# A graph network kernel: TensorE's products are used a round later, VectorE compares three groups ahead, and attributes times weights are formed from three bf16 parts

## What was changed

TensorE's round over a group is reordered: in round g it forms h of group g, turns `x[dst]` and `x[src]` of group g+2 (before: g+1), forms m of group g-1 (before: g, at the end of the round) and the result q of group g-2 (before: g-1). p_h gets two banks, p_q one, the node products two. ScalarE copies the looked-up counts out of PSUM for VectorE. VectorE compares three groups ahead. The gathers end 8 groups ahead of the scatters instead of 6. The attributes are loaded in batches of 8 groups, split by VectorE into three bf16 parts, stored twice to device memory and loaded back per group as 96 rows; two bf16 matmuls take the place of the float32 one.

```diff
-LEAD, SHORT = X_SRC + 2, 6
+LEAD, SHORT = X_SRC + 2, 8
...
             def load_attr(g):
                 if g >= GROUPS:
                     return
+                k, r = divmod(g, BATCH)
+                wait(sp, s_attr_out, 32 * (k + 1))
                 wait(sp, s_h_mm, g - ATTR + 1)
-                sp.dma_start(attr[g % ATTR][:], attrT[:, g * GROUP:(g + 1) * GROUP]).then_inc(s_attr[g % ATTR], 16)
+                rows = attr_dram[k, :, :, r * DE:(r + 1) * DE, :].rearrange("j i f e -> (j i) f e")
+                sp.dma_start(attr[g % ATTR][:], rows).then_inc(s_attr[g % ATTR], 16)
+
+            def store_attr(k):
+                sp.wait_ge(s_attr_split, 4 * (k + 1))
+                for j in range(2):
+                    sp.dma_start(attr_dram[k, j].rearrange("i p e -> p i e"), attr_parts[:]).then_inc(s_attr_out, 16)
...
-            for g in range(ATTR):
-                load_attr(g)
             sp.wait_ge(s_first, 1)
...
             sp.wait_ge(s_first_row, 16)
+            store_attr(0)
+            for g in range(ATTR):
+                load_attr(g)
             sp.wait_ge(s_fits_i, 1)
...
+            def m_mm(g):
                 wait(pe, s_hT, g + 1)
                 wait(pe, s_mT, g)
                 nc.tensor.matmul(p_m, w_e2[:], hT[g % 2], start=True, stop=True).then_inc(s_m_mm, 1)
...
+            def h_mm(g):
+
+                wait(pe, s_attr[g % ATTR], 16 * (g // ATTR + 1))
+                nc.tensor.matmul(p_h[g % 2], w_attr_hm[:], attr[g % ATTR][:], start=True, stop=False)
+                nc.tensor.matmul(p_h[g % 2], w_attr_l[0:PARTS, :], attr[g % ATTR][0:PARTS, :], start=False, stop=False)
+                wait(pe, s_xsT, g + 1)
+                nc.tensor.matmul(p_h[g % 2], w_src[:], xsT[g % 2], start=False, stop=False)
+                wait(pe, s_xdT, g + 1)
+                nc.tensor.matmul(p_h[g % 2], w_dst[:], xdT[g % 2], start=False, stop=True).then_inc(s_h_mm, 1)
+
+            pe.wait_ge(s_before_tile, 1)
+            for g in range(2):
+                turn_src(g)
+                turn_dst(g)
+                look_up(g)
+            for g in range(GROUPS + 2):
+                if g < GROUPS:
+                    h_mm(g)
+                turn_dst(g + 2)
+                if 1 <= g <= GROUPS:
+                    m_mm(g - 1)
+                self_mm(g, 0)
+                turn_src(g + 2)
+                if g >= 2:
+                    q_mm(g - 2)
+                self_mm(g, 1)
+                look_up(g + 2)
...
+            def split_attr(k):
+
+                wait(dve, s_attr_in, 16 * (k + 1))
+                wait(dve, s_attr_out, 32 * k)
+                V.tensor_copy(attr_parts[:, 0, :], attr_left[:]).then_inc(s_attr_split, 1)
+                dve.wait_ge(s_attr_split, 4 * k + 1)
+                V.tensor_tensor(attr_left[:], attr_left[:], attr_parts[:, 0, :], ALU.subtract).then_inc(s_attr_split, 1)
+                dve.wait_ge(s_attr_split, 4 * k + 2)
+                V.tensor_copy(attr_parts[:, 1, :], attr_left[:]).then_inc(s_attr_split, 1)
+                dve.wait_ge(s_attr_split, 4 * k + 3)
+                V.tensor_tensor(attr_parts[:, 2, :], attr_left[:], attr_parts[:, 1, :], ALU.subtract).then_inc(s_attr_split, 1)
...
             compare_edges(0)
             compare_edges(1)
             copy_xs(0)
             find_pos(0)
-            for g in range(GROUPS):
-                copy_xs(g + 1)
-                if g > 0:
-                    copy_q(g - 1)
-                find_pos(g + 1)
-                compare_edges(g + 2)
-            copy_q(GROUPS - 1)
+            copy_xs(1)
+            find_pos(1)
+            compare_edges(2)
+            for g in range(GROUPS + 2):
+                compare_edges(g + 3)
+                copy_xs(g + 2)
+                if g >= 2:
+                    copy_q(g - 2)
+                find_pos(g + 2)
+                if g % BATCH == 1 and g // BATCH + 1 < BATCHES:
+                    split_attr(g // BATCH + 1)
```

More of the change, by code:

```diff
@@ L57, in padded_edges, with gnn_kernel @@
     return (E + GROUP - 1) // GROUP * GROUP
-def gnn_kernel(nc, E, x, x_wide, xT, src_all, src_idx, dst_idx, dst_g, attrT, w1s, w1d, w1a, eb1, w2, eb2, nw1a, nb1, nw1b, nw2, nb2,
+def gnn_kernel(nc, E, x, x_wide, xT, src_all, src_idx, dst_idx, dst_g, attr_batches, w1s, w1d, w1a, eb1, w2, eb2, nw1a, nb1, nw1b, nw2, nb2,
                out):
     N = x.shape[0]
-    DE = attrT.shape[0]
+    DE = w1a.shape[0]
+    BATCHES, BATCH = attr_batches.shape[0], P // DE
+    PARTS, TWICE = 3 * DE, 6 * DE
     GROUPS = dst_g.shape[0]
@@ L87, in gnn_kernel @@
     u0_dram = nc.dram_tensor("u0_dram", (STORED, P, BLOCK), F32, kind="Internal").ap()
+    attr_dram = nc.dram_tensor("attr_dram", (BATCHES, 2, 3, P, GROUP), BF16, kind="Internal").ap()
     q_dram = nc.dram_tensor("q_dram", (P, D), F32, kind="Internal").ap()
@@ L98, in gnn_kernel @@
         bank = [psum[i // 2][:, i % 2 * BANK:(i % 2 + 1) * BANK] for i in range(8)]
-        p_src, p_dst, p_h, p_m = bank[0], bank[1], bank[2], bank[3]
-        p_q = bank[4:6]
-        p_look, p_self = bank[6][:, 0:TILES * FINE], bank[7][:, 0:HALF]
+        p_src, p_dst, p_h, p_m, p_q = bank[0], bank[1], bank[2:4], bank[4], bank[5]
+        p_self = [b[:, 0:HALF] for b in bank[6:8]]
+        p_look = bank[7][:, HALF:HALF + TILES * FINE]
         p_count, p_fit = bank[0:4], bank[6][0:1, 0:P]
@@ L105, in gnn_kernel @@
             sb(n, [P, D]) for n in ("w_src", "w_dst", "w_e2", "w_self", "w_agg", "w_out"))
-        w_attr = sb("w_attr", [DE, D])
+        w_attr_hm, w_attr_l = sb("w_attr_hm", [TWICE, D], BF16), sb("w_attr_l", [TWICE, D], BF16)
         b_e1, b_e2, b_n1 = sb("b_e1", [P, 1]), sb("b_e2", [P, 1]), sb("b_n1", [P, 1])
@@ L131, in gnn_kernel @@
         xsT, xdT, hT, mT = ([work[:, (4 + 2 * k + s) * GROUP:(5 + 2 * k + s) * GROUP] for s in range(2)] for k in range(4))
-        attr = [sb(f"attr{s}", [DE, GROUP]) for s in range(ATTR)]
+        attr = [sb(f"attr{s}", [TWICE, GROUP], BF16) for s in range(ATTR)]
+        attr_left, attr_parts = sb("attr_left", [P, GROUP]), sb("attr_parts", [P, 3, GROUP], BF16)
         is_coarseT = [sb(f"is_coarseT{s}", [P, GROUP], F16) for s in range(2)]
         same = sb("same", [P, TILES, P], F16)
+        look_in = [sb(f"look_in{s}", [P, TILES * FINE]) for s in range(2)]
         hit, look = sb("hit", [P, TILES, FINE]), sb("look", [P, TILES])
@@ L163, in gnn_kernel @@
             worst, worst_all, fits = tmp("worst", [P, 1]), tmp("worst_all", [1, 1]), tmp("fits", [1, 1])
+            w_attr, w_sum = tmp("w_attr", [TWICE, D]), tmp("w_sum", [TWICE, D])
+            w_high, w_mid = tmp("w_high", [TWICE, D], BF16), tmp("w_mid", [TWICE, D], BF16)
+            is_first, is_second = tmp("is_first", [TWICE, 1]), tmp("is_second", [TWICE, 1])
             b_high, b_mid = tmp("b_high", [P, D], BF16), tmp("b_mid", [P, D], BF16)
@@ L223, in gnn_kernel @@
         s_scattered = [sem(f"s_scattered{s}") for s in range(Q)]
+        s_attr_in, s_attr_split, s_attr_out, s_w_attr = (sem(n) for n in ("s_attr_in", "s_attr_split", "s_attr_out", "s_w_attr"))
         s_src_turned, s_dst_turned, s_pick, s_xsT, s_xdT = (
@@ L227, in gnn_kernel @@
             sem(n) for n in ("s_h_mm", "s_hT", "s_m_mm", "s_mT", "s_q_mm", "s_q"))
-        s_is_coarseT, s_in_tile, s_in_tile_row, s_look_mm, s_hit, s_look, s_pos = (
-            sem(n) for n in ("s_is_coarseT", "s_in_tile", "s_in_tile_row", "s_look_mm", "s_hit", "s_look", "s_pos"))
+        s_is_coarseT, s_in_tile, s_in_tile_row, s_look_mm, s_look_in, s_hit, s_look, s_pos = (
+            sem(n) for n in ("s_is_coarseT", "s_in_tile", "s_in_tile_row", "s_look_mm", "s_look_in", "s_hit", "s_look", "s_pos"))
         s_slots_in = [sem(f"s_slots_in{s}") for s in range(SLOTS_IN)]
@@ L293, in halves_before, with halves_by_round @@
             return sum(len(halves(self_block(j))) for j in range(i))
+        def halves_by_round(g):
+            return halves_before(min(max(g - SELF_FROM, 0), NODE_BLOCKS))
         def u0_stored(i):
@@ L378, in _ @@
             sp.dma_start(dst_i[:], dst_g.rearrange("g (t p) -> g t p", p=P)).then_inc(s_dst_i, 16)
-            for dst_sb, src_dram in ((w_src, w1s), (w_dst, w1d), (w_attr, w1a), (w_e2, w2), (w_agg, nw1b), (w_self, nw1a),
+            for dst_sb, src_dram in ((w_src, w1s), (w_dst, w1d), (w_e2, w2), (w_agg, nw1b), (w_self, nw1a),
                                      (w_out, nw2)):
                 sp.dma_start(dst_sb[:], src_dram).then_inc(s_weights, 16)
+            sp.dma_start(w_attr[:], w1a.unsqueeze(0).to_broadcast([6, DE, D])).then_inc(s_weights, 16)
+            sp.dma_start(attr_left[:], attr_batches[0]).then_inc(s_attr_in, 16)
             for dst_sb, src_dram in ((b_e1, eb1), (b_e2, eb2), (b_n1, nb1)):
@@ L389, in load_attr, with serve_attr @@
                     return
+                k, r = divmod(g, BATCH)
+                wait(sp, s_attr_out, 32 * (k + 1))
                 wait(sp, s_h_mm, g - ATTR + 1)
```

(132 more changed lines are left out.)

## The computation

```python
edge_input = concatenate([x[src], x[dst], edge_attr], axis=-1)
h = silu(edge_input @ eW1 + eb1)
m_ij = silu(h @ eW2 + eb2)
agg = segment_sum(m_ij, src, num_segments=50000)
update = silu(concatenate([x, agg], axis=-1) @ nW1 + nb1) @ nW2 + nb2
out = layernorm(x + (x + update))
```

## Baseline

| what | before |
|---|---|
| median of three runs | 1351.93 us |
| profiled execution, its own time / span | 1351.57 us / 1350.0 us |
| TensorE (PE) busy | 1146.3 us, 85% |
| VectorE (DVE) busy | 750.5 us, 56% |
| ScalarE (ACT) busy | 468.3 us, 35% |
| GpSimd (POOL) busy | 1049.2 us, 78% |
| POOL in the first 180 us | 115 gathers, 6 scatters, 0.3 us of idle released by DVE |
| POOL's last scatter starts | 1036.81 us |
| PE's last product of the edge stage starts | 1026.81 us |
| attributes times weights (L719) | 111.9 us for 98 groups |
| mean granted clock, 200 to 600 us / 700 to 900 us | 1.00 / 0.88 |
| DMA share, 90 to 200 / 200 to 310 / 700 to 900 us | 0.81 / 0.70 / 0.60 |

### One profiled run, no edit

How to read it: one execution, slowest core, us unless ns; L and a number is a source line. 1 busy time by engine, 2 the same in 40 slices (tenths; PEclk the granted TensorE clock), 3 DMA queues, 4 the chain that set the end, 5 groups by cost and what they waited for, 6 DMA issues and landing times.

```text
span 1350.0 us, 21182 instructions
## 1 busy us (share of the span) xinstructions
PE 1146.3 (85%) x6237; PEld 812.3 (60%) x6237; DVE 750.5 (56%) x2820; ACT 468.3 (35%) x846; POOL 1049.2 (78%) x1268
## 2 busy tenths in 40 slices
PE   2837999999999999996775888888895999999994
PEld 2824566666565565554443555555553998888884
DVE  8973565554555454452332443444432788888884
ACT  0002223333333333231221222222221677777774
POOL 8877777777777777777777777777775688998885
PEclk9999999999999999998887889888888899999997
DMA  9999756777677777765555566655633799999992
GB/s 325 412 412 408 216 162 187 222 228 223 207 221 213 216 211 221 217 210 177 148 179 164 160 188 188 202 179 188 180 89 107 250 410 410 409 410 410 400 410 110
DMA packets 183321, 333.48 MB, mean 247 GB/s; under 512 B 25647, under 2 KB 89695, under 8 KB 183204
## 3 DMA queue, kind: packets, MB, share of 16 engines
q1 hardware_dynamic: 136580, 211.68, 47.0%
q0 software_dynamic: 25024, 52.10, 13.1%
q10 hardware_dynamic: 21600, 68.32, 12.8%
HBM read 215.94 MB, written 116.06 MB: 246 GB/s over the span
## 4 chain that ended last, share of the span: by engine, by line
POOL 38%; PE 28%; issue 13%; DMA 12%; DVE 7%; ACT 1%; SPq 0%; POOLq 0%; ACTq 0%; DVEq 0%
POOL table L556 21%; POOL ring L508 16%; DMA ring<-table 9%; PE psum L751 7%; PE psum L677 4%; PE psum L766 3%; PE psum L721 2%; PE psum L719 2%; PE psum L733 2%; PE psum L708 2%; PE psum L723 2%; DVE work L923 2%; DMA edge_rows<-edges_dram 2%; DMA ring<-x_d,idx_src 2%; PE psum L664 1%
## 5 line engine op out<-in xcount | busy, mean ns | idle before, releaser
L508 POOL DMA_INDIRECT ring<-x_d,idx_src x391 | 408.4, 1045 | 119.1 <-issue 117.6
L556 POOL DMA_INDIRECT table<-qs,pos x391 | 387.2, 990 | 119.1 <-issue 117.6
L1001 DVE COPY work<-psum 128x512 f32<-128x512 f32 x98 | 67.8, 691 | 378.5 <-PE psum L664 367.6
L677 PEld LDWEIGHTS psum<-work,windows 128*128 128x128 f32 x980 | 172.4, 194 | 103.0 <-issue 86.9
L677 PE MATMUL psum<-work,windows 128*128 128x256 f32 (+1 forms) x980 | 191.7, 343 | 33.2 <-DVE work L1011 18.7
L751 PE MATMUL psum<-work,ring 128*128 128x80 f32 x1250 | 157.9, 281 | 32.2 <-DVE work L1066 27.6
L751 PEld LDWEIGHTS psum<-work,ring 128*128 128x128 f32 x1250 | 150.0, 196 | 41.8 <-issue 24.2
L809 ACT ACTIVATE work<-psum,b_e 128x512 f32<-128x512 f32 x98 | 67.3, 687 | 231.9 <-PE psum L723 231.9
L664 PE MATMUL psum<-ident,ring 128*128 128x128 f32 x392 | 66.0, 296 | 75.9 <-DMA ring<-x_d,idx_src 75.3
L700 PE MATMUL psum<-xT_in,w_self 128*128 128x320 f32 x314 | 123.2, 475 | 0.0
L721 PE MATMUL psum<-work,w_src 128*128 128x512 f32 x196 | 112.2, 655 | 7.9 <-DVE work L1001 7.9
(11 more groups left out here) (123 smaller groups left out, 1550.0 us busy)
## 6 DMA issues: line engine op xcount, KB each, us to landing
ring<-table SPq DMA_DIRECT2D x79, 528.0 KB, 11.2
table<-empty ACTq DMA_DIRECT2D x9, 4224.0 KB, 41.3
edge_rows<-edges_dram SPq DMA_DIRECT2D x98, 384.0 KB, 5.2
windows<-x_wide_d SPq DMA_DIRECT2D x98, 320.0 KB, 5.0
xT_in<-xT_d SPq DMA_DIRECT2D x78, 320.0 KB
out<-windows ACTq DMA_DIRECT2D x78, 320.0 KB, 6.2
u_dram<-u_out SPq DMA_DIRECT2D x64, 320.0 KB
own_x<-x_d SPq DMA_DIRECT2D x48, 320.0 KB, 8.2
```

Source lines behind the costliest of these rows:

```text
L508: pool.indirect_dma_start(rows, None, x[:, :], bass.IndirectOffsetOnAxis(ap=idx[:, g * TILES + t:g * TILES + t + 1], axis=0)).then_inc(don ...
L556: pool.indirect_dma_start(table[:, :], bass.IndirectOffsetOnAxis(ap=pos[:, g * TILES + t:g * TILES + t + 1], axis=0), q[g % Q][:, t, :], None,
L677: last = nc.tensor.matmul(p_dst[:, tiles], window[g % WINDOWS][:, j, :], pick[g % 2][:, places], start=j == 1, stop=j == 4, skip_group_che ...
```

## Measured

The edit hardly moved the run time (+0.19%).

The changed kernel takes 1353.18 us (median of 23 runs, 1351.07 to 1355.85) against 1351.08 us for the kernel before, run beside it (23 runs, 1348.35 to 1353.54). The ratio is 1.0019, 95% interval 1.0012 to 1.0026: about 2.5 us slower (1.6 to 3.5 us by the interval). The interval reaches to both sides of 0.2%. The profiled execution has a span of 1351.3 us (before 1350.0).

A forecast was written before the change was run, and what follows sets the result against it. GpSimd's 782 indirect DMAs were taken to bound the edge stage: 408.4 + 387.2 + 117.6 + 117.6 = 1030.8 us, last scatter at 1036.81 us. With the last part untouched and 0 to 2 us likely cost: 1353 us, range 1347 to 1363.

The forecast's parts named there:

- The main cause of the unchanged time: Edge stage: GpSimd's stream of 782 indirect DMAs, 1030.8 us with gaps, sets the end; a shorter TensorE round gives nothing.
- TensorE's share of 85%: Whole span: TensorE is busy 85% of it, yet was said not to set the end of the edge stage.
- The size of TensorE's gain: TensorE's attribute product: saves perhaps 0.7 us of its 1.14 us per group, only letting TensorE wait longer.
- The later start: Start of the edge stage: even 25 us later, first result at about 165 us, before the first scatter near 170 us.
- The idle time of TensorE before the last part: Before the last part: TensorE idles some us longer, perhaps at a lower clock; the last part itself untouched.
- The step that was mis-sized: Edge stage: about 1.3 us of VectorE splits per 8 groups, twelve times, beside a stream that does not wait for them.
- the likely cost: Whole kernel: the change likely costs 0 to 2 us.
- its bad case: Edge stage: start slips beyond the gathers' cover or VectorE's float32 passes slow GpSimd's issues, together 8 us, so 1360 us.

## Looking back

### Why the prediction was right

The forecast was 1353 us, 1347 to 1363, with no change within 0.2% the likeliest; 1353.18 us was measured, ratio 1.0019. That it came out within 0.2% and not beyond is luck in part: the interval of the ratio, 1.0012 to 1.0026, reaches to both sides, and the forecast gave the two 0.46 and 0.34.

**The main cause of the unchanged time.** The edge stage ends when GpSimd has issued its 782 indirect DMAs, and the change removes none of them. One takes about 1.29 us with its gap, so a group's eight take 10.3 us (an estimate), more than TensorE's round of 8.16 us. The forecast read this from the fact that the busy time and the gaps of the stream add up to 1030.8 us, with a last scatter at 1036.81 us and no wait over 0.3 us. What shows it: with half of the gathers left out the kernel before fell from 1351 to 1213.59 us, GpSimd began to wait for q (78 waits, 104.9 us), and the changed kernel with the same gathers left out took 1182.99 us. So the change shortens TensorE's round as it set out to do (8.16 to 7.57 us with a node block in it), worth 30.6 us where TensorE is the limit and nothing where it is not. TensorE's share of 85% was no sign that it set the time: with GpSimd setting the pace VectorE waited for earlier scatters to land before it copied q (78.8 us in all, 73.4 of them from 330 to 600 us) and its matmuls waited for gathers after that (75.3 us, from 600 us on).

**The size of TensorE's gain** was put at 0.7 us per group for the attribute product. The round got 0.59 us shorter at a granted clock of 1.00; with the new order but the old float32 product it was 8.06 us, so the product gave 0.49 us and the new order 0.10. The term was too large, and it changed nothing in the forecast, since TensorE was not the limit.

**The later start** was put at up to 25 us and hidden behind GpSimd's first gathers. TensorE's first products with `w_src` came at 142.15 in place of 117.11 us, and GpSimd's 101st DMA at 154.16 in place of 153.74 us: hidden, as said. The first result was copied for its scatter at 159.93 us (put at about 165), and the first scatter started at 169.74 us (put near 170; before the change it was 169.16).

**The idle time of TensorE before the last part** was feared to lower its clock there. The granted clock from 1040 to 1100 us was 0.87 in place of 0.88, and the last part took 312.1 us in place of 313.2: no cost.

**The step that was mis-sized is the cost.** The forecast put 1.3 us of VectorE splits per batch beside a stream that, it said, does not wait for them; it gave 0 to 2 us as the likely cost without saying where they would arise, and kept the slowing of GpSimd's issues for its bad case. The splits take 2.24 us per batch, and passes of this kind, though the stream waits on no semaphore for them, do slow it inside its issues. Adding 192 copies (82 us of VectorE) moved the changed kernel from 1.0019 to 1.0084 times the time of before, adding 120 subtractions (83 us) to 1.0098: 0.11 to 0.13 us per us. At that price the 26.9 us of splits in the edge stage would cost 2.9 to 3.5 us. The rows of the changed kernel show less: the 31 issues beside a split are 1.1 us above 0.97 us each. The measured cost is 2.5 us. With the attribute path left out the ratio was 1.0003 (0.9993 to 1.0013), so the path as a whole carries most of it. That VectorE passes lengthen the stream is shown by the added passes; that the splits alone make the 2.5 us is not, since they were not taken out with stores and loads kept. With the added traffic doubled the ratio was 1.0023 (1.0013 to 1.0033) in place of 1.0019, which leaves room for a share of the traffic. How the cost divides between the two stays open.

The Trainium skill, page "SBUF — State Buffer", section "Who interferes with whom", names a port pair that VectorE and GpSimd share and says that while VectorE is in a mode that uses both of its port pairs, one engine fully blocks the other. The trace agrees that VectorE's copies lengthen GpSimd's issues of indirect DMAs (0.98 to 1.24 us under one train of copies, in place of 0.97); that it is this port no run shows. The same section says that a two-input operation such as a subtraction has no such mode, that with both inputs in SBUF it contends only with what GpSimd reads, and it infers that the writing of descriptors is left alone. The inference does not carry over to the issue of an indirect DMA as a whole: 36 of 71 issues under trains of subtractions took 1.14 to 1.16 us, and the time rose by about 11 us. At which step the issue is held up, a read or another, no run shows.

### What to carry to other kernels

Add up the busy time and the gaps of the engine that issues indirect DMAs. Where they fill the stage from start to end, as here, only fewer or cheaper issues shorten it, and a shorter round of TensorE is worth nothing, however busy TensorE looks. A stream without waits is not a stream without costs: price added VectorE passes from SBUF to SBUF beside it, here 0.11 to 0.13 us for each us of passes in trains; the short splits of this change show 1.1 us for 26.9 us in the rows. Where a cost is smaller than the scatter of single executions (here 1348 to 1354 us for one kernel), one profile does not place it: that takes many runs of both, and a run with the suspected part alone taken out. To see whether a hidden gain is real, run both kernels with part of the limiting stream left out.

### What the runs showed of the hardware

Not expected was how little it matters which kind of pass VectorE runs. Under trains of subtractions with two SBUF inputs 43 of 71 issues of an indirect DMA took over 1.03 us, most of them 1.14 to 1.16 us; under trains of copies it was 57 of 85, most of them 1.04 to 1.24 us. In the plan of the kernel before, with VectorE busy without a pause on 0/1 comparisons (float16), an issue took 1.58 or 1.59 us seven times in a row, as its timeline shows:

```profile
48.18 1.59 POOL L508 DMA_INDIRECT ring<-x_d,idx_src  x1 [0.30 <-issue]
50.07 1.58 POOL L508 DMA_INDIRECT ring<-x_d,idx_src  x1 [0.30 <-issue]
51.96 1.59 POOL L508 DMA_INDIRECT ring<-x_d,idx_src  x1 [0.30 <-issue]
```

VectorE's copies out of PSUM (0.69 us each) hardly met slow issues: of 114 overlaps of the q copy with an issue before the change, 3 were with a slow one, of 88 overlaps of the `is_coarseT` comparison 46 were. (An overlap is not yet a cause: the issues beside that comparison often run beside the other passes of `compare_edges` too.) Whether the comparisons of the plan are worth moving was not tried.
